# Attention and layers in one block: weight parts made in earlier passes, the layer norm's scale applied to activations

## Chip, cores and metric

The kernel runs on 1 core of one Trainium2 chip. The metric is the device time of one execution in microseconds; the median of several runs counts. PE is TensorE, ACT ScalarE, DVE VectorE, POOL GpSimd, SP SyncE.

## The reference

The input x is 8 x 512 x 256. It is normalised over its last axis to xn. Two branches follow. `s` is a causal attention of each of the 8 batches (512 tokens, one head of 256, rotated queries and keys). `g` takes the same numbers as 2 batches of 2048 tokens through two layers:

```
h = shift_token(x)                       # second half of the channels from the token before
q, k, v = split(h @ wqkv)                # 8 heads of 64
q, k = rotary_xpos(l2norm(q) * qs, l2norm(k) * ks)
x = x + local_attention(q, k, v) @ wo    # window 128, own and previous block
h = layer_norm(shift_token(x)) * ln_g + ln_b
a, gate = split(h @ w1 + b1)             # hidden 682
x = x + (a * gelu(gate)) @ w2 + b2
...
out = x + s * silu(g)
```

The cut call on 2 x 2048 tokens is seen below as 8 runs of 512 tokens in the order that the program takes them.

## The kernel before, in words

Activations of the layers stay transposed in SBUF (`xT`, channels on partitions). Products in which precision matters are made from three fp32r matmuls: operands are split in a high part (rounded to fp32r by an ACT Copy) and a low part (the rest, a subtraction on DVE or POOL), and high x high, high x low and low x high are summed in PSUM. This holds for the weights too: `wq_hi`/`wq_lo` (the layer's wqkv), `w1_hi`/`w1_lo`, `wo_hi`/`wo_lo`, `w2_hi`/`w2_lo`, made once for each layer.

The program has two blocks with an order written out by hand for each engine; semaphores tie them together.

The first block, `attention_block`, is a software pipeline of nine passes over the 8 batches (here attention pass 1 to 9; the code counts i from 0). A pass makes the front of batch i (normalise, transpose, project in tiles of 128 tokens, rotate, transpose again) among the back of batch i-1 (scores, softmax, transposes of P, values). DVE and POOL rotate: POOL multiplies with the sine table (L340, L341), DVE with the cosine table (L488) and adds (L491). In pass 9 there is only the back of the last batch. Around it the weights of layer 0 are made: `high_wqkv` and `high_w1` on ACT (L149, L154), `low_wqkv` and `low_w1` on DVE (L159, L163), wo and w2 (L169, L173, L183, L189). The layer norm's scale is folded into w1 there (`scale=gcol`), and its offset goes into the bias by `b1_products` (L197), 22 matmuls of one column each, which PE runs as 44 records. POOL makes four tables of cosines and sines with the q and k scales (L329).

The second block, `layers_block`, is a pipeline of 17 passes (layer pass 1 to 17, i from 0). Pass 1 is the attention of batch 0 in layer 0. Passes 2 to 16 make the attention of one batch and the feed-forward of the batch before; pass 9 is the turn (attention in layer 1, feed-forward in layer 0), and the weights of layer 1 are made in passes 8 and 9. Pass 17 is the last feed-forward and the output, with SiLU and transposes back. A pass runs so:

- `project` (L1245): four tiles of 128 tokens, each three chunks (q, k, v) of six 128x512 matmuls, into four PSUM banks in turn. ACT squares q and k (L876) and evacuates v (L892); DVE rotates q and k straight from PSUM into `rot` and `t2` (L1048, L1054), reduces the squares (L1058) and clamps them (L1060); ACT makes the inverse norms (L881, L883); POOL adds (L812) and scales (L819). A chunk waits for the chunk four before it to be evacuated.
- Between them the layer norm of the feed-forward: mean (L1252), difference, square, variance (L1256), Ln and Exp, product (L1144); then ACT copies the high part `fhi` (L962) and POOL subtracts the low part `flo` (L834).
- `hidden` j = 0 to 5 (L1271): products with w1, Gelu (L910), gate (L1068), high and low part of u; among them `transposes` of rot (L1293) and their evacuation, queries on ACT (L901), keys on DVE (L1124).
- `scores` for 8 units of a head pair and half a batch (L1310), masked minima on DVE (L1104), softmax on ACT (L943), scaling on POOL (L859), transposes (L1324), values (L1340); among them `down`, the products with w2 (L1281).
- `output` (L1358), then DVE adds to xT (L1222) and prepares the next layer norm (L1228, L1229).

ACT changes its function table before the first Gelu and before the softmax of a pass.

Of the kernel before, what the change touches and what calls it, by code (L numbers as in the profile page):

```python
# [7 lines left out]
ALU = mybir.AluOpType  # L8
# [60 lines left out]
class Weights:  # L69
# [4 lines left out]
    def __init__(self, ctx, nc, io):  # L74
# [17 lines left out]
        self.b1raw = sb("b1raw", [P, LAYERS, W1T])  # L92
# [5 lines left out]
        names = ("wq_in0 wq_in1 w1_in small tabs w1pad w2pad wo_in wo_hi wo_lo w2_in w2_hi w2_lo b1pad wq_hi wq_lo w1_hi w1_lo b1_ps b1_sb").split()  # L98
# [23 lines left out]
    def load_small(self, sp, scl, scls):  # L122
# [3 lines left out]
        for l in range(LAYERS):  # L126
# [11 lines left out]
            for s in range(2):  # L138
                full = b1[s * HID:s * HID + HFULL * P].rearrange("(j p) -> p j", p=P)
                sp.dma_start(self.b1raw[:, l, s * HFULL:(s + 1) * HFULL], full, allow_slow_non_contiguous=True).then_inc(small, 16)  # L140
                rest = b1[s * HID + HFULL * P:(s + 1) * HID].rearrange("(p j) -> p j", j=1)
                sp.dma_start(self.b1raw[s * GATE0:s * GATE0 + HREM, l, 2 * HFULL:W1T], rest, allow_slow_non_contiguous=True).then_inc(small, 16)
# [4 lines left out]
    def high_wqkv(self, act, layer, stage, k):  # L147
        act.wait_ge(self.S[f"wq_in{k}"], 16 * (layer + 1))
        act.activation(self.wq_hi[:, k, :], stage[:, k, :], ACT.Copy).then_inc(self.S["wq_hi"], 1)  # L149

    def high_w1(self, act, layer, stage, k):
        act.wait_ge(self.S["w1_in"], 64 * (layer + 1))
        act.wait_ge(self.S["small"], self.SMALL)
# [3 lines left out]
    def low_wqkv(self, dve, layer, stage, k):  # L157
        dve.wait_ge(self.S["wq_hi"], KD * layer + k + 1)
        dve.tensor_tensor(self.wq_lo[:, k, :], stage[:, k, :], self.wq_hi[:, k, :].bitcast(F32), ALU.subtract).then_inc(self.S["wq_lo"], 1)  # L159

    def low_w1(self, dve, layer, stage, k):
        dve.wait_ge(self.S["w1_hi"], KD * layer + k + 1)
        dve.scalar_tensor_tensor(out=self.w1_lo[:, k, :], in0=stage[:, k, :], scalar=self.gcol[:, layer, k:k + 1],  # L163
                                 in1=self.w1_hi[:, k, :].bitcast(F32), op0=ALU.mult, op1=ALU.subtract).then_inc(self.S["w1_lo"], 1)

# [26 lines left out]
    def b1_products(self, pe, layer, stage, ps):  # L192
        pe.wait_ge(self.S["w1_in"], 64 * (layer + 1))
        pe.wait_ge(self.S["small"], self.SMALL)
        for j in range(W1T):
            for k in range(KD):
# [1320 lines left out]
```

## Time and profile before

| | us |
|---|---|
| median of 3 runs | 1464.26 |
| lowest, highest | 1463.81, 1464.95 |
| the profiled execution | 1466.16 |
| its span | 1464.4 |
| granted TensorE clock, mean share of full | 0.983 |

| engine | busy us | share |
|---|---|---|
| PE | 1397.7 | 95% |
| PE weight load | 1066.0 | 73% |
| DVE | 961.4 | 66% |
| ACT | 853.1 | 58% |
| POOL | 754.2 | 52% |

A row of the timeline gives the start, the time until its end, the engine, the line, the operation with the tiles written and read, and in brackets how long the engine had been idle and what ended that. Matmuls overlap: the distance between two starts is what one costs.

### The profile page before, as it was taken

How to read it: one execution, taken by the hardware profiler on the slowest of the kernel's cores; microseconds unless marked ns; L12 is line 12 of the kernel's file. 1: busy time of each engine (PE TensorE's matmuls, PEld its weight loads, DVE VectorE, ACT ScalarE, POOL GpSimd, SP SyncE). 2: the span in 40 equal slices, each digit the busy share in tenths (PEclk: the TensorE clock that was granted, in tenths of full speed). 3: DMA queues.
4: the chain of work that ended last, by engine and by line, in shares of the span. 5: the costliest groups of instructions: out<-in, count | busy, mean ns of one | idle time of the engine just before them, and what ended most of it. 6: DMA issues, size and time to landing. Idle time of an engine off the chain costs nothing.

```text
span 1464.4 us, 24262 instructions
## 1 busy us (share of the span) xinstructions
PE 1397.7 (95%) x7828; PEld 1066.0 (73%) x7828; DVE 961.4 (66%) x2664; ACT 853.1 (58%) x2175; POOL 754.2 (52%) x514
## 2 busy tenths in 40 slices
PE   5999978999999999999999999999999999999987
PEld 5778766677777777777776767777777777777766
DVE  5767657666666666667576767676766666666666
ACT  3555555564646465656566574747474747565763
POOL 2333336383837373737474643747373738383810
PEclk9999989999999999999999999999999999999998
DMA  7111020000000000000001010000000000000037
GB/s 213 30 57 52 20 68 1 1 1 1 0 0 0 0 0 0 0 0 0 0 1 46 14 59 1 1 0 0 0 0 0 0 0 0 0 0 0 0 106 238
DMA packets 35239, 33.28 MB, mean 23 GB/s; under 512 B 8364, under 2 KB 32896, under 8 KB 35200
## 3 DMA queue, kind: packets, MB, share of 16 engines
q1 hardware_dynamic: 35200, 32.79, 7.0%
q8 instruction: 21, 0.34, 0.1%
q14 instruction: 18, 0.15, 0.0%
HBM read 24.39 MB, written 8.39 MB: 22 GB/s over the span
## 4 chain that ended last, share of the span: by engine, by line
PE 72%; ACT 6%; issue 3%; DVE 1%; POOL 1%; DMA 1%; ACTq 0%; SPq 0%; DVEq 0%; POOLq 0%
PE l_psF L1271 9%; PE l_ring L1245 9%; PE l_psP L1245 9%; PE l_ring L1271 7%; PE l_ring L1340 7%; PE l_psP L1324 7%; PE l_psF L1358 6%; PE l_psS L1281 5%; ACT l_att L943 4%; PE l_psS L1293 4%; PE l_psF L1310 4%; PE l_ring L1281 2%; PE l_psS L1310 2%; PE l_psF L1252 1%; PE l_psF L1256 1%
## 5 line engine op out<-in xcount | busy, mean ns | idle before, releaser
L812 POOL TENSOR_TENSOR l_att<-l_att 128x1024 f32<-128x1024 f32 x64 | 154.1, 2408 | 322.6 <-DVE l_att L1054 322.6
L859 POOL TENSOR_TENSOR l_att<-l_att,l_rinv 128x1024 f32<-128x1024 f32 x64 | 121.2, 1894 | 66.9 <-DVE l_rinv L1111 66.0
L923 ACT ACTIVATE l_att<-l_psP 128x384 f32<-128x384 f32 (+1 forms) x128 | 70.2, 548 | 130.5 <-PE l_psP L1324 130.5
L828 POOL TENSOR_TENSOR l_u_lo<-l_att,l_u_hi 128x512 fp32r<-128x512 f32 x90 | 115.4, 1291 | 58.2 <-ACT l_u_hi L918 58.2
L1116 DVE COPY l_att<-l_psP 128x384 f32<-128x384 f32 (+1 forms) x128 | 78.8, 616 | 85.5 <-PE l_psP L1324 85.2
L1324 PE MATMUL l_psP<-ident,l_att 128*128 128x128 f32 x896 | 125.2, 280 | 2.2 <-DVE l_att L1116 1.5
L1324 PEld LDWEIGHTS l_psP<-ident,l_att 128*128 128x128 f32 x896 | 99.2, 142 | 32.1 <-issue 30.0
L819 POOL TENSOR_TENSOR l_att<-l_att,l_rn 128x1024 f32<-128x1024 f32 x64 | 121.6, 1913 | 0.0
L943 ACT ACTIVATE l_att<-l_psF,l_nb 128x256 f32<-128x256 f32 x256 | 117.8, 483 | 0.0
L1104 DVE CUSTOM_DVE_ANT_0 l_psF<-l_psF,w_mask 128x256 f32<-128x256 f32 x256 | 101.0, 455 | 24.2 <-issue 24.2
L1340 PE MATMUL l_ring<-l_att 128*64 128x256 f32 (+1 forms) x1024 | 111.5, 360 | 1.4 <-ACT l_att L923 1.4
L943 ACT ACTIVATE l_att<-l_psS,l_nb 128x128 f32<-128x128 f32 (+1 forms) x256 | 104.6, 431 | 3.2 <-DVE l_nb L1104 2.8
L1340 PEld LDWEIGHTS l_ring<-l_att 128*64 128x64 f32 x1024 | 68.2, 137 | 51.7 <-issue 17.6
L1068 DVE SCALAR_TENSOR_TENSOR l_att<-l_psF,w_b,l_att 128x512 f32<-128x512 f32 x45 | 33.8, 750 | 108.2 <-ACT l_att L910 108.2
L1104 DVE CUSTOM_DVE_ANT_0 l_psS<-l_psS,w_mask 128x128 f32<-128x128 f32 (+1 forms) x256 | 83.4, 386 | 19.6 <-issue 19.6
L876 ACT ACTIVATE l_att<-l_ring 128x512 f32<-128x512 f32 x64 | 38.1, 596 | 96.6 <-PE l_ring L1245 96.6
L340 POOL TENSOR_TENSOR a_t<-a_raw,a_tables 128x256 f32<-128x256 f32 x32 | 29.4, 917 | 121.9 <-ACT a_raw L355 121.9
L1245 PE MATMUL l_psP<-w_wq_hi,l_hhi 128*128 128x512 f32 x192 | 87.8, 457 | 0.0
L1245 PE MATMUL l_ring<-w_wq_hi,l_hhi 128*128 128x512 f32 x192 | 77.0, 401 | 7.6 <-POOL l_hlo L823 6.6
L1271 PE MATMUL l_psF<-l_fhi,w_w_hi 128*128 128x512 f32 x192 | 80.7, 421 | 0.0
L1310 PE MATMUL l_psF<-l_att 64*128 64x256 f32 x512 | 71.5, 398 | 9.6 <-ACT l_att L943 9.3
L1058 DVE TENSOR_REDUCE l_ssq<-l_att 128x16 f32<-128x1024 f32 x64 | 77.2, 1206 | 0.0
(203 smaller groups left out, 4064.3 us busy)
## 6 DMA issues: line engine op xcount, KB each, us to landing
a_tables<-in_x SPq DMA_DIRECT2D x8, 512.0 KB, 4.2
scratch_s<-a_o SPq DMA_DIRECT2D x8, 512.0 KB, 3.0
l_att<-in_x SPq DMA_DIRECT2D x8, 512.0 KB, 8.7
l_att<-scratch_s SPq DMA_DIRECT2D x8, 512.0 KB, 9.7
out_dram<-l_att SPq DMA_DIRECT2D x7, 512.0 KB, 6.3
aw_stage<-in_wqkv SPq DMA_DIRECT2D x2, 768.0 KB, 7.5
l_att<-in_wqkv SPq DMA_DIRECT2D x2, 768.0 KB, 5.2
w_w_raw<-in_w SPq DMA_DIRECT2D x2, 640.0 KB
```

Of the source, the lines that this page charges most:

```text
L812: pool.tensor_tensor(rot[:, t, :], rot[:, t, :], t2[t % 2], ALU.add).then_inc(S["added"], 1)
L819: pool.tensor_tensor(r, r, along(rn[:, t, :], DH), ALU.mult).then_inc(S["rot_done"], 1)
L828: pool.tensor_tensor(U_lo[0:rows, j, :], gate_of(j, attn)[0:rows, :], U_hi[0:rows, j, :].bitcast(F32), ALU.subtract).then_inc(S["u_lo"], 1)
L859: pool.tensor_tensor(pr, pr, along(inv, 2 * P), ALU.mult).then_inc(S["p_done"], 1)
L943: last = act.activation(Pr[u % 3][:, g * 2 * P + c0:(g + 1) * 2 * P], ps[:, g * 2 * P + c0:(g + 1) * 2 * P], ACT.Exp, bias=nb[:, u % 3, g: ...
L1104: last = dve.tensor_tensor_reduce(out=block, in0=block, in1=maskT[:, c0:2 * P], scale=1.0, scalar=3e38, op0=ALU.add, op1=ALU.min, accum_ou ...
L1245: last = pe.matmul(proj_of[(3 * t + c) % 4], a[:, k, t * P:(t + 1) * P], w[:, k, c * INNER:(c + 1) * INNER], start=(m == 0), stop=(m == 3 ...
L1271: last = pe.matmul(hidden_of[j % 2][bank], w[:, k, tile * P:(tile + 1) * P], a[:, k, :], start=(m == 0), stop=(m == 3 * KD - 1))
L1281: last = pe.matmul(down_of[c], w[:, k, c * P:(c + 1) * P], u[:, k, :], start=(k == 0 and m == 0), stop=(k == HT - 1 and m == 2))
L1310: last = pe.matmul(ps[:, par * 512 + tt * 2 * P + c0:par * 512 + (tt + 1) * 2 * P], QT[rows, pair, t * P:(t + 1) * P], KT[rows, pair, max( ...
L1324: last = pe.transpose(psP[:, dst:dst + P], Pr[u % 3][:, src:src + P], ident[:, :])
L1340: last = pe.matmul(ring[pair % 2][rows, t * P:t * P + w], V[:, t, h * DH:(h + 1) * DH], PT[:, par, t * 2 * P:t * 2 * P + w], start=(t == 0 ...
```

## The change

One block holds both parts. The buffers of the attention part now lie inside those of the layers part, and the weights of layer 0 have places of their own, so that they can be made while attention still runs. In detail:

1. `wq_hi`/`wq_lo` are made in three column parts (q, k, v) instead of two row parts, for layer 0 in attention pass 7 (ACT among its softmaxes, DVE after its last rotation); the four tables on POOL move from pass 9 to the end of pass 7. `hhi`/`hlo` of the first layer batch are made in pass 8.
2. The three chunks of tile 0 of layer pass 1 stand in attention pass 9, each ahead of a set of transposes.
3. w1, wo and w2 of layer 0 are prepared inside layer pass 1; w1 is loaded behind the last write of attention. In the turn, wo is prepared among the units of the softmax, w1's low parts after the last `OT_lo`, w2's after the next layer norm's first step.
4. w1 isn't scaled any more and `b1_products` is gone: the layer norm's scale and offset are applied to the normalised activations, by two activations that write `fhi` and two that write `dF` in place (`affine`); `flo` waits for these.
5. `hidden` 0 is split: the products with `fhi` first, then the transposes, then those with `flo`. On POOL `scale` 1 stands ahead of `flo`, and on DVE the keys' evacuation ahead of the gate.

```diff
-    def high_w1(self, act, layer, stage, k):
-        act.activation(self.w1_hi[:, k, :], stage[:, k, :], ACT.Copy, scale=self.gcol[:, layer, k:k + 1]).then_inc(self.S["w1_hi"], 1)
+    def high_w1(self, act, layer, stage, k):
+        act.activation(self.w1_hi[:, k, :], stage[:, k, :], ACT.Copy).then_inc(self.S["w1_hi"], 1)
...
-    def b1_products(self, pe, layer, stage, ps):
...
+        def prepare(i, part):
+            if isinstance(i, int) and i == B - 2:
+                W.high_wqkv(act, 0, stage_q, part)
+            if isinstance(i, int) and i == B - 1 and part == 2:
+                first_high(act)
...
+            if isinstance(i, int) and i == B - 2:
+                for c in range(3):
+                    W.low_wqkv(dve, 0, stage_q, c)
...
+            if isinstance(i, int) and i == B - 2:
+                layer_tables()
+            if isinstance(i, int) and i == B - 1:
+                first_low(pool)
...
+    def first_projection(pe, c):
+        pe.wait_ge(C.a_proj, 2 * TT * B)
+        chunk(pe, 0, 0, c, 0)
...
                 def high_f():
                     ge(act, S["hn_done"], i)
-                    act.activation(fhi[:, :, :], dF, ACT.Copy).then_inc(S["f_hi"], 1)
+                    for k in range(KD):
+                        last = act.activation(fhi[:, k, :], dF[:, k], ACT.Identity, scale=W.gcol[:, lf, k:k + 1], bias=W.bcol[:, lf, k:k + 1])
+                    last.then_inc(S["f_hi"], 1)
+                def affine():
+                    for k in range(KD):
+                        last = act.activation(dF[:, k], dF[:, k], ACT.Identity, scale=W.gcol[:, lf, k:k + 1], bias=W.bcol[:, lf, k:k + 1])
+                    last.then_inc(S["affine_done"], 1)
...
                     if ffn:
-                        hidden(i, j, attn)
+                        if j == 0:
+                            hidden(i, j, attn, ("hi",))
                     if attn and j < TT:
                         transposes(i, j)
+                    if ffn and j == 0:
+                        hidden(i, j, attn, ("lo",))
```

The order of the instructions at three places follows. First PE in attention pass 9; `l_ring` and `l_psP` are the banks that both parts now share, L799 is a chunk's matmul, L638 the transposes of P, L647 the values. Before:

```order
L618 MATMUL a_psS<-a_qk 128x512
L619 MATMUL a_psS<-a_mask,identb 128x128
L626 MATMUL a_psP<-ident,a_p 128x128 [waits a_pT_sb,a_exp_done]
L626 MATMUL a_psP<-ident,a_p 128x128 x2
L635 MATMUL a_psO<-a_v,a_pt 128x256 [waits a_o_sb,a_proj_sb,a_pT_sb]
```

Now:

```order
L630 MATMUL l_psS<-a_qk 128x512
L631 MATMUL l_psS<-a_mask,identb 128x128
L799 MATMUL l_ring<-w_wq_hi,l_hhi 128x512 [waits w_wq_lo,a_proj_sb]
L799 MATMUL l_ring<-w_wq_lo,l_hhi 128x512
L799 MATMUL l_ring<-w_wq_hi,l_hlo 128x512
...
L638 MATMUL l_psF<-ident,a_p 128x128 [waits a_pT_sb,a_exp_done]
L638 MATMUL l_psF<-ident,a_p 128x128 x2
L647 MATMUL l_psP<-a_v,a_pt 128x256 [waits a_o_sb,a_proj_sb,a_pT_sb]
```

A chunk now stands between the scores and the transposes, and two more stand ahead of later ones.

Second, DVE from the end of attention pass 7 on. L512 and L515 are the last rotation, L161 the low parts of wqkv, L520 the maxima of the next pass and L505 `hlo` of its batch:

```order
L512 TENSOR_TENSOR a_rot<-a_raw,a_tables 128x512 [waits a_proj_sb]
L515 TENSOR_TENSOR a_rot<-a_rot,a_t_64 128x512 [waits a_t2_done,a_t1_done]
L161 TENSOR_TENSOR w_wq_lo<-aw_stage,w_wq_hi 128x2x512 [waits w_wq_hi] x3
L520 TENSOR_REDUCE a_nb<-l_psS 128x1 [waits a_s_ps]
L505 TENSOR_TENSOR a_hlo<-l_ring,a_hhi 128x512 [waits a_xT_hi,a_xT_ps]
L505 TENSOR_TENSOR a_hlo<-l_ring,a_hhi 128x512 [waits a_xT_hi]
```

Before, L491 (the same addition) was followed by L496 (the same maxima) at once, and the two subtractions of L159 stood at the end of pass 9.

Third, ACT in layer passes 2 to 16, at the third evacuation of v. Before:

```order
L892 ACTIVATE l_att<-l_ring 128x512 [waits l_proj_ps]
L962 ACTIVATE l_fhi<-l_ffn 128x1024 [waits l_hn_done]
L41 ISA
L876 ACTIVATE l_att<-l_ring 128x512 [waits l_ssq_done,l_proj_ps]
L881 ACTIVATE l_lnq<-l_lnq 128x16 [waits l_clamped]
```

Now:

```order
L927 ACTIVATE l_att<-l_ring 128x512 [waits l_proj_ps]
L998 ACTIVATE l_fhi<-l_ffn,w_b,w_g 128x512 [waits l_hn_done]
L998 ACTIVATE l_fhi<-l_ffn,w_b,w_g 128x512
L1003 ACTIVATE l_ffn<-l_ffn,w_b,w_g 128x512 x2
L42 ISA
L911 ACTIVATE l_att<-l_ring 128x512 [waits l_ssq_done,l_proj_ps]
```

Four activations with two operands per partition (`w_g`, `w_b`) stand where one stood, ahead of the last tile's first square (L876, now L911).

## Rows read from the trace of the kernel before

**Rows 1.** The profile's page, busy time of each engine (us, share, instructions).
```profile
PE 1397.7 (95%) x7828; PEld 1066.0 (73%) x7828; DVE 961.4 (66%) x2664; ACT 853.1 (58%) x2175; POOL 754.2 (52%) x514
```

**Rows 2.** Timeline (start, us, engine, line, operation), PE between the two blocks.
```profile
203.50 6.70 PE L197 MATMUL a_psT<-w_b,a_tables 128*128 128x1 f32 x44
...
216.76 0.76 PE L1245 MATMUL l_ring<-w_wq_hi,l_hhi 128*128 128x512 f32 x1 [6.55 <-POOL l_hlo L823]
...
235.14 1.03 PE L1293 MATMUL l_psS<-ident,l_att 128*128 128x128 f32 x8
```

**Rows 3.** Timeline, VectorE, first and last row of the rotations of layer pass 1.
```profile
220.32 0.69 DVE L1048 TENSOR_TENSOR l_att<-l_ring,w_cos 128x512 f32<-128x512 f32 x1 [6.77 <-ACT l_att L876]
...
237.08 0.19 DVE L1060 TENSOR_REDUCE l_lnq<-l_ssq 128x16 f32<-128x32 f32 x1
```

**Rows 4.** Timeline, VectorE, first and last row of one rotation, third layer pass.
```profile
368.76 0.68 DVE L1048 TENSOR_TENSOR l_att<-l_psP,w_cos 128x512 f32<-128x512 f32 x1
...
372.53 0.19 DVE L1060 TENSOR_REDUCE l_lnq<-l_ssq 128x16 f32<-128x32 f32 x1
```

**Rows 5.** Timeline, VectorE, the maxima at the start of the eighth attention pass.
```profile
170.49 0.29 DVE L496 TENSOR_REDUCE a_nb<-a_psS 128x1 f32<-128x128 f32 x1 [4.37 <-PE a_psS L619]
```

**Rows 6.** Timeline, VectorE and GpSimd, with and without the other beside it.
```profile
165.43 0.69 DVE L491 TENSOR_TENSOR a_rot<-a_rot,a_t 128x512 f32<-128x512 f32 x1
...
187.67 1.66 DVE L491 TENSOR_TENSOR a_rot<-a_rot,a_t 128x512 f32<-128x512 f32 x1
...
190.43 1.28 POOL L329 TENSOR_TENSOR w_cos<-w_cos,a_scl 128x512 f32<-128x512 f32 x1
...
208.77 1.22 DVE L173 TENSOR_TENSOR w_wo_lo<-w_wo_raw,w_wo_hi 128x1024 fp32r<-128x1024 f32 x1
...
845.22 2.03 DVE L173 TENSOR_TENSOR w_wo_lo<-w_wo_raw,w_wo_hi 128x1024 fp32r<-128x1024 f32 x1
```

**Rows 7.** Timeline, PE, first scores of layer pass 1.
```profile
245.01 0.93 PE L1310 MATMUL l_psS<-l_att 64*128 64x128 f32 x8 [0.88 <-DVE l_att L1124]
```

**Rows 8.** Timeline, PE, last down products and what follows, passes 9 and 16.
```profile
872.33 0.48 PE L1281 MATMUL l_psS<-l_u_hi,w_w_hi 128*128 128x512 f32 x1
...
891.16 0.49 PE L1245 MATMUL l_ring<-w_wq_hi,l_hhi 128*128 128x512 f32 x1
...
1405.34 0.48 PE L1281 MATMUL l_psS<-l_u_hi,w_w_hi 128*128 128x512 f32 x1
...
1414.69 0.60 PE L1350 MATMUL l_psP<-ident,xT 128*128 128x128 f32 x4
```

**Rows 9.** Timeline, PE and VectorE, around the turn, and PE in pass 3.
```profile
397.98 0.93 PE L1310 MATMUL l_psS<-l_att 64*128 64x128 f32 x8 [0.41 <-ACT l_att L943]
...
804.81 0.50 PE L1245 MATMUL l_ring<-w_wq_hi,l_hhi 128*128 128x512 f32 x1 [1.02 <-DVE w_wq_lo L159]
...
849.79 0.93 PE L1310 MATMUL l_psS<-l_att 64*128 64x128 f32 x8 [2.45 <-ACT l_att L943]
...
889.01 1.82 DVE L189 TENSOR_TENSOR w_w_lo<-w_w_raw,w_w_hi 128x1280 fp32r<-128x1280 f32 x2 [0.77 <-ACT w_w_hi L183]
```

**Rows 10.** Timeline, ScalarE, layer norm and first Gelu of layer pass 3.
```profile
370.08 1.05 ACT L962 ACTIVATE l_fhi<-l_ffn 128x1024 fp32r<-128x1024 f32 x1
...
371.03 0.58 ACT L876 ACTIVATE l_att<-l_ring 128x512 f32<-128x512 f32 x1
...
378.47 0.69 ACT L910 ACTIVATE l_att<-l_psF,w_b 128x512 f32<-128x512 f32 x1
...
379.05 0.59 ACT L901 ACTIVATE l_att<-l_psS 128x512 f32<-128x512 f32 x1
```

**Rows 11.** Waits (engine, line, releaser: total us, times, longest), TensorE's weight loads.
```profile
PEld l_psF L1271 <- POOL l_flo L834: 5.4, 15, 0.4
```

**Rows 12.** Timeline, PE, second transposes of pass 3, and the last pass.
```profile
380.24 1.07 PE L1293 MATMUL l_psS<-ident,l_att 128*128 128x128 f32 x8
...
1429.81 1.09 PE L1350 MATMUL l_psP<-ident,xT 128*128 128x128 f32 x4 [3.13 <-ACT xT L928]
```

More of the change, by code:

```diff
@@ L1 @@
+import math
 from contextlib import ExitStack
@@ L97, in __init__ @@
         self.maskT = sb("mask", [P, 2 * P], BF16)
-        names = ("wq_in0 wq_in1 w1_in small tabs w1pad w2pad wo_in wo_hi wo_lo w2_in w2_hi w2_lo b1pad wq_hi wq_lo w1_hi w1_lo b1_ps b1_sb").split()
+        names = ("wq_in0 wq_in1 w1_in small tabs w1pad w2pad wo_in wo_hi wo_lo w2_in w2_hi w2_lo b1pad wq_hi wq_lo w1_hi w1_lo").split()
         self.S = {n: ctx.enter_context(nc.semaphore("w_" + n)) for n in names}
@@ L144, with high_wqkv @@
     SMALL = 16 * (1 + LAYERS * (2 + 2 * 3 + 3 + 4))
-    def high_wqkv(self, act, layer, stage, k):
-        act.wait_ge(self.S[f"wq_in{k}"], 16 * (layer + 1))
-        act.activation(self.wq_hi[:, k, :], stage[:, k, :], ACT.Copy).then_inc(self.S["wq_hi"], 1)
+    def high_wqkv(self, act, layer, stage, c):
+        for k in range(KD):
+            act.wait_ge(self.S[f"wq_in{k}"], 16 * (layer + 1))
+        cols = slice(c * INNER, (c + 1) * INNER)
+        act.activation(self.wq_hi[:, :, cols], stage[:, :, cols], ACT.Copy).then_inc(self.S["wq_hi"], 1)
@@ L190, in low_w2 @@
         last.then_inc(self.S["w2_lo"], 1)
-    def b1_products(self, pe, layer, stage, ps):
[L193 to L196, printed above, removed]
-                last = pe.matmul(ps[:, j:j + 1], stage[:, k, j * P:(j + 1) * P], self.bcol[:, layer, k:k + 1], start=(k == 0), stop=(k == KD - 1))
-        last.then_inc(self.S["b1_ps"], 1)
-    def b1_columns(self, dve, layer, ps):
-        dve.wait_ge(self.S["b1_ps"], layer + 1)
-        dve.tensor_tensor(self.b1col[:, layer, :], ps[:, 0:W1T], self.b1raw[:, layer, :], ALU.add).then_inc(self.S["b1_sb"], 1)
@@ L680, in layers_block, with __init__ @@
[L680 to L686 removed]
+class Shared:
+    def __init__(self, ctx, nc):
+        def sb(name, shape, dt=F32):
+            place = up32(nc.sbuf_base)
+            return place, ctx.enter_context(nc.sbuf_tensor("l_" + name, shape, dt))
         def pb(name, n=1):
             return ctx.enter_context(nc.psum_tensor("l_" + name, [P, 512 * n], F32))
[L691 to L1444 removed]
@@ L1454, in build, with _ @@
         W = Weights(ctx, nc, io)
-        attention_block(nc, ctx, io, W, xT, ident, identb, ones, epsc)
-        layers_block(nc, ctx, io, W, xT, ident, identb, ones, epsc)
+        C = Shared(ctx, nc)
+        layers, lead = layers_programs(nc, ctx, io, W, C, xT, ident, identb, ones, epsc)
+        attention = attention_programs(nc, ctx, io, W, C, xT, ident, identb, ones, epsc, *lead)
+        block = ctx.enter_context(nc.Block())
+        @block.sync
+        def _(sp):
+            attention[0](sp)
+            layers[0](sp)
+        @block.gpsimd
+        def _(pool):
+            attention[1](pool)
+            layers[1](pool)
+        @block.scalar
+        def _(act):
+            attention[2](act)
+            layers[2](act)
+        @block.vector
+        def _(dve):
+            attention[3](dve)
+            layers[3](dve)
+        @block.tensor
+        def _(pe):
+            attention[4](pe)
+            layers[4](pe)
 def shape_constants():
```

2205 lines of the change are left out of this document (1106 added, 1099 removed).

## The prediction

> **What bounds the kernel now.** I read the page first: PE is busy for 1397.7 of 1464.4 us [rows 1], so a change gains only where PE waits, runs slowly or does work that goes away. The waits of PE and the timeline of each engine then show four such places. At the seam between the two blocks PE's last attention work ends at 203.50, where 22 one-column products (44 records, 6.70 us) begin, and the first projection starts only at 216.76, after 6.55 us of idle time [rows 2]. At the turn from layer 0 to layer 1 the same products stand inside a pass. In each of the 15 passes with attention and feed-forward together PE waits for `flo`, 5.4 us in all, 0.36 us each [rows 11]. In layer pass 17 a chain of ScalarE work holds PE back. Elsewhere PE is fed.
>
> A "chunk" is six 128x512 matmuls of a projection; 12 of them take 216.76 to 235.14 [rows 2], 1.4 us each once the first slow ones are past.
>
> **1. The seam.** Between 203.50 and 216.76, 13.3 us of PE's time go [rows 2]. Into the last attention pass go three chunks, 4.2 us, of which I let some 0.2 fall into its small gaps: its last values end at about 207.5. Two evacuations of some 0.6 us (as in [rows 10]) follow, and VectorE can start the rotations at 208.7, where before it started at 220.32 [rows 3]. From there VectorE, not PE, sets the pace: four rotations took 16.95 us while PE fed them (220.32 to 237.27) [rows 3]; in a later pass one takes 3.9 us from start to end (368.76 to 372.72) [rows 4]. Three chunks lie ready, so 4 x 3.9 and 0.27 for the added memset: they end at 224.6 instead of 237.27. **Gain 12.7.** The first load of ScalarE's table and the barrier lay in the gap that I have already counted.
>
> **2. The price of moving `wq_lo` into pass 7.** Three VectorE subtractions of 1024 columns (1.22 us for one alone, [rows 6]) now follow the last rotation of attention pass 7, and GpSimd's four table products (1.28 us each, [rows 6]) start beside them, where before they stood beside the emptier last pass. VectorE was idle there for 4.37 us [rows 5], so alone they would fit: 3.5 us. But the rows show that such pairs don't run together: the same 512-column addition takes 0.69 us with GpSimd idle and 1.66 us beside a table product, and the 1024-column subtraction 2.03 us instead of 1.22 [rows 6]. In each case the surplus is about what the GpSimd instruction had still to run. Taking turns, three subtractions and the three products left over take about 7 us, and VectorE reaches the maxima of the next pass 3.7 us late (174.2 for 170.49 [rows 5]), from where the first projection of that pass hangs on it. About 3.0 reach PE; the early `hlo` on GpSimd delays the last rotation of attention pass 8 in the same way, 0.4. **Cost 3.4**, bounds 0 (no blocking) and 4.5.
>
> The Trainium skill ("SBUF — State Buffer", on the port pair that VectorE and GpSimd share) has it that a VectorE instruction with two SBUF inputs and a GpSimd instruction that reads SBUF exclude each other for whole instructions. With bandwidth merely shared, at the rows' worst ratio of 0.4, VectorE would come 2.8 us late instead of 3.7. The trace agrees with the rule: the surplus is the partner's remainder.
>
> **3. Preparing `wo` and `w1` inside the first layer pass.** ScalarE makes `w1`'s high parts (1.3 us each, scaled from [rows 10]) ahead of the first two evacuations of transposed queries, and VectorE makes three low parts (1.2, 1.6, 1.6 us, scaled from [rows 6]) between those of the keys. Before, 7.74 us lay between the last rotation (237.27) and the first scores (245.01 [rows 7]). ScalarE's 1.3 twice and VectorE's 4.4 lengthen a chain of evacuation, transposes, evacuation; with GpSimd still scaling and making the next `hlo`, VectorE is also blocked. Walked through instruction by instruction it becomes 8.9 us without blocking and 11.8 with every collision; I take 10.9. **Cost 3.2**, bounds 1.1 and 4.1. PE is idle more in this stretch than before and may run at the lower clock (1.2 GHz) for longer; from nothing to 3 us, I take 1.0. `w2`'s parts, at the end of the pass on ScalarE and GpSimd, lie beside the output projection and cost nothing; if that cover were gone they'd cost about 5 (scaled from [rows 6]). `w1` is loaded behind the last scratch write, by my walk some 6 us before it is wanted.
>
> Seam in all: 12.7 - 3.4 - 3.2 - 1.0 = **5.1**.
>
> **4. The turn.** From the last three down products to the next projection, pass 9 takes 872.33 to 891.16, 18.83 us; the same stretch of the last pass takes 1405.34 to 1414.69, 9.35 [rows 8]. The difference, **9.5**, is the products and the slow matmuls behind them, and both go. `wo`'s high and low part leave the place ahead of the softmax, where scores waited 2.45 us instead of the usual 0.41 [rows 9]; at units 4 and 5 ScalarE is idle between two evacuations, and VectorE's delay is taken up behind the down product: **gain 2.0**. The wait of 1.02 us for `wq_lo` at 804.81 [rows 9] goes, as only a third is needed first, but VectorE, which finishes no sooner, paces that projection: **0.5**. Against it, `w2_lo` (1.82 us, before in an idle place [rows 9]) now stands behind `h_ready`, ahead of the rotations of the next pass, and VectorE has no slack there until the Gelus: **cost 1.8**. `w1_lo`, now together behind the last `OT_lo`, fits its 3.2 us of waiting for the output projection: 0. Turn: 9.5 + 2.0 + 0.5 - 1.8 = **10.2**, bounds 7.5 and 11.5.
>
> **5. The affine step of the layer norm, in 16 passes.** One Copy of 1024 columns (370.08 to the next start at 371.03, 0.95 us [rows 10]) becomes four Identities of 512 with two per-partition operands each. A 512-column activation takes 0.59 without such an operand and 0.69 with one [rows 10]; so 0.78 with two, some 0.69 from start to start: 2.75 us, **1.8 more** on ScalarE, ahead of the last tile's evacuation. VectorE waits for that evacuation, the last Ln and Exp and the Gelu table wait for VectorE: by my walk the first Gelu and the first query evacuation come 0.7 later than before. That evacuation ended at 379.64 [rows 10] and PE took up the next transposes at 380.24 [rows 12]: 0.6 of slack, all used. The other side: `hidden` 0 now starts on `fhi` alone, its third on `flo` comes after eight matmuls and a set of transposes, 2.7 us later, which covers `flo`'s delay (scale 1 ahead of it, then the affine step); the 0.36 us wait goes, but PE then meets the 0.1 that it would still wait at the transposes. Per pass I take -0.1, bounds -0.3 and +0.36; x15: **-1.5**. Layer pass 17, the feed-forward alone, has no cover: ScalarE's 1.8 us lie ahead of the SiLU for which PE already waits 3.13 us [rows 12]. **Cost 1.8.**
>
> **Sum.** 5.1 + 10.2 - 1.5 - 1.8 = 12.0 us. The profiled execution took 1466.16 (span 1464.4), 1.9 more than the median of 1464.26; so 1454.2 for a run like it, 1452.3 at the median. I predict **1452.3**.
>
> **Rivals.**
> - *Covers hold* (no blocking between VectorE and GpSimd that matters). Then the costs of 2 and 3 are 0.4 and 1.1 and the clock's 0: gain 18.1, **1446.2**. For it: 4.37 us of idle time in front of the maxima. Against it: 1.66 and 2.03 us in [rows 6].
> - *`flo` alone mattered.* ScalarE's surplus stays hidden in all 15 passes and each gives back 0.36: 6.9 more than the forecast, **1445.4**. Against it: slack of 0.6 against 0.7.
> - *Slower: the affine step on the critical path.* If the 1.8 us reach PE in each of 15 passes, at the place between the third and fourth evacuation, 27 us are lost instead of 1.5: **1477.8**. It decides from 0.9 us a pass, where 15 passes eat the other terms' 13.5. For it: ScalarE and VectorE are nearly gapless there; against it: 0.6 slack and PE's 0.36 wait. A milder form, 0.7 to 1.1 a pass, ends within 0.2%.
> - *The chunks don't come early*: a late `hlo` or `wq_lo` holds PE inside the last attention pass, and the three chunks' 4.2 us return: **1456.5**. By the order `hlo` follows pass 8's products on GpSimd, well ahead of need.
>
> **Chances.** Forecast 0.55, covers hold 0.20, `flo` 0.12, chunks late 0.05, slower 0.05, mild form 0.03. A measurement of this kernel tells 0.2% (2.9 us, so 1461.3 and 1467.2) from no change. Faster: the first four, 0.92; same 0.03; slower 0.05. The range takes in the two rivals near 1445 and, above, the upper bounds of 2, 3, 5 and the clock together: **1443 to 1460**, leaving out the slower case and both far tails.
>
> **What would show it.** The seam: no one-column products, chunks between the transposes of the last attention pass, first rotation near 212 (208.7 and the 3.4 of part 2), first scores near 240. A VectorE low part of 2 us or more beside a table product at the end of pass 7. At the turn 9.4 to 11 us from the last down products to the next projection. In a middle pass: four Identities 0.7 apart, no wait of PE for `flo`, a wait of 0.1 at the second transposes, and the same length of a pass. The forecast is wrong if a middle pass becomes longer or shorter by more than 0.3 us, or if the first scores come before 236 or after 243.

## The result, and the profile after

The changed kernel takes 1461.0 us (median of 17 runs, 1456.93 to 1462.66) against 1464.03 of the kernel before (17 runs, 1462.8 to 1466.89): ratio 0.9975, 95% interval 0.9969 to 0.9982. It is faster by 3.0 us, where 12.0 were forecast (1452.3 from 1464.26), and it lies above the range's end of 1460. The forecast's direction held, its size was four times too large.

The page of the changed kernel, span and busy times (compare [rows 1]):

```profile
span 1458.5 us, 24147 instructions
PE 1386.5 (95%) x7740; PEld 1053.0 (72%) x7740; DVE 966.1 (66%) x2663; ACT 875.6 (60%) x2224; POOL 762.2 (52%) x515
```

PE lost 88 records and 11.2 us of work. ScalarE has 22.5 us more.

Timeline of the changed kernel, VectorE: the moved low parts of `wqkv` in attention pass 7, then the start of the first rotation, the end of the last, and the added low parts among the evacuations of the keys (start, us, engine, line, operation):

```profile
164.62 6.71 DVE L161 TENSOR_TENSOR w_wq_lo<-aw_stage,w_wq_hi 128x1024 fp32r<-128x1024 f32 x3
...
211.46 0.69 DVE L1095 TENSOR_TENSOR l_att<-l_ring,w_cos 128x512 f32<-128x512 f32 x1 [4.14 <-ACT l_att L911]
...
227.04 0.19 DVE L1107 TENSOR_REDUCE l_lnq<-l_ssq 128x16 f32<-128x32 f32 x1
...
227.74 2.33 DVE L173 TENSOR_TENSOR w_wo_lo<-w_wo_raw,w_wo_hi 128x1024 fp32r<-128x1024 f32 x1
...
232.21 2.97 DVE L165 TENSOR_TENSOR w_w_lo<-l_ffn,w_w_hi 128x1408 fp32r<-128x1408 f32 x1
...
235.71 2.99 DVE L165 TENSOR_TENSOR w_w_lo<-l_ffn,w_w_hi 128x1408 fp32r<-128x1408 f32 x1
```

Read in absolute times, the seam up to the first scores went as forecast: low parts 6.71 us (about 7 forecast), first rotation at 211.46 (near 212), last one done at 227.2 (228.0). But this execution was 2.2 us ahead of the first profile of the kernel before already at 35 us, so the table below compares times from a mark behind the start. The same kernel's PE after that:

```profile
229.62 1.94 PE L1341 MATMUL l_psS<-ident,l_att 128*128 128x128 f32 x8 [4.42 <-ACT l_att L936]
231.90 2.94 PE L1341 MATMUL l_psS<-ident,l_att 128*128 128x128 f32 x12 [0.33 <-POOL l_att L856]
235.93 0.63 PE L1341 MATMUL l_psS<-ident,l_att 128*128 128x128 f32 x4 [1.09 <-DVE l_att L1171]
...
265.11 3.02 PE L1388 MATMUL l_ring<-l_att 128*64 128x256 f32 x16 [1.44 <-ACT l_att L958]
```

PE waits 8.7 us in four pieces up to the first scores (2.88 of them ahead of these, which start at 239.44; 240 was forecast). The transposes behind the first wait show what such waits bring: eight take 1.94 us where eight take 1.04 at 224.17. The last row lies 26 us behind the first scores, behind three more waits (0.53, 0.74 and 1.44 us), and sixteen value matmuls take 3.02 us there instead of 1.73. The windows of the changed kernel (start:end and length, then busy us and instructions of PE, weight loads, VectorE, ScalarE and GpSimd, then the granted clock as a share of full, and the DMA's share and GB/s) say the same:

```profile
225.00:240.00 15.00, 6.28 (x30) 4.87 (x30) 12.74 (x12) 7.47 (x10) 12.22 (x5) 0.71 0.00 0
240.00:252.00 12.00, 10.72 (x52) 7.26 (x50) 7.60 (x48) 7.69 (x33) 5.12 (x5) 0.51 0.00 0
252.00:268.00 16.00, 13.30 (x103) 9.06 (x101) 8.93 (x40) 10.40 (x39) 8.91 (x7) 0.92 0.01 2
```

PE was at the lower of its two levels (1.2 GHz) from 240 to 252, while it was 89% busy: it pays for waits that are over.

A stretch at the lower clock lies further ahead too, in attention pass 8, behind a wait of 2.73 us that the late maxima bring. The window from 160 to 180 of the changed kernel, and that of its second profile:

```profile
160.00:180.00 20.00, 17.20 (x91) 13.30 (x92) 15.77 (x19) 8.95 (x21) 12.09 (x8) 0.91 0.08 27
160.00:180.00 20.00, 16.85 (x96) 13.02 (x96) 17.58 (x21) 10.63 (x23) 13.93 (x10) 1.00 0.08 27
```

In both profiles of the kernel before the clock is 1.00 there. The 1.5 us by which the second profile reaches the first scores sooner fall right behind the wait: from the scores that end it to the next transposes of P PE takes 4.52 us in the first (172.17 to 176.69) and 2.93 in the second (174.16 to 177.09).

A middle pass of the changed kernel, ScalarE (compare [rows 10]):

```profile
368.49 1.51 ACT L998 ACTIVATE l_fhi<-l_ffn,w_b,w_g 128x512 fp32r<-128x512 f32 x2
369.90 1.51 ACT L1003 ACTIVATE l_ffn<-l_ffn,w_b,w_g 128x512 f32<-128x512 f32 x2
371.32 0.58 ACT L911 ACTIVATE l_att<-l_ring 128x512 f32<-128x512 f32 x1
```

and what hangs on it: VectorE's last rotation, then ScalarE's first evacuation of queries and PE's transposes of tile 1, which wait for it (before: [rows 10] and [rows 12]):

```profile
371.93 0.69 DVE L1095 TENSOR_TENSOR l_att<-l_ring,w_cos 128x512 f32<-128x512 f32 x1 [0.81 <-ACT l_att L911]
```

```profile
378.28 0.59 ACT L936 ACTIVATE l_att<-l_psS 128x512 f32<-128x512 f32 x1
...
379.01 1.06 PE L1341 MATMUL l_psS<-ident,l_att 128*128 128x128 f32 x8 [0.38 <-ACT l_att L936]
```

Four Identities, 2.83 us from first start to the next square (2.75 forecast); VectorE starts 0.8 late; PE waits 0.38 where 0.1 was forecast. The copy of `x` into `l_ffn` that ends each pass comes every 75.11 us, before every 74.77 (357.44 to 432.21):

```profile
355.84 0.69 DVE L1286 TENSOR_SCALAR l_ffn<-xT 128x1024 f32 x1
...
430.95 0.69 DVE L1286 TENSOR_SCALAR l_ffn<-xT 128x1024 f32 x1
```

At the turn the last three down products start at 870.95 and the next projection at 880.29, 9.34 us (18.83 before [rows 8], 17.20 in the second profile of the kernel before); the scores' wait there is 0.41 (2.45 before [rows 9]):

```profile
847.82 0.93 PE L1358 MATMUL l_psS<-l_att 64*128 64x128 f32 x8 [0.41 <-ACT l_att L978]
...
870.95 0.48 PE L1329 MATMUL l_psS<-l_u_hi,w_w_hi 128*128 128x512 f32 x1
...
880.29 0.40 PE L799 MATMUL l_ring<-w_wq_hi,l_hhi 128*128 128x512 f32 x1
```

In the last pass PE's wait behind the added ScalarE work became 5.39 us ([rows 12] has 3.13):

```profile
1423.97 1.09 PE L1398 MATMUL l_psP<-ident,xT 128*128 128x128 f32 x4 [5.39 <-ACT xT L963]
```

**Where the time went.** Each kernel was profiled twice (the second profiles are the runs "before again" and "changed again" below). The marks are VectorE's copy of `x` in attention pass 2, PE's first scores, and the copy into `l_ffn` at the end of layer passes 1, 8, 10 and 16. All in us:

| stretch | before | again | changed | again | change | forecast |
|---|---|---|---|---|---|---|
| start to copy in attention pass 2 | 37.09 | 34.78 | 34.91 | 36.82 | -0.1 | 0 |
| to the first scores | 207.92 | 208.82 | 204.53 | 203.06 | -4.6 | -5.1 |
| to the end of layer pass 1 | 37.50 | 36.37 | 41.07 | 38.93 | +3.1 | 0 |
| passes 2 to 8 | 524.08 | 524.03 | 526.81 | 526.87 | +2.8 | +0.7 |
| passes 9 and 10, the turn | 161.75 | 161.59 | 151.59 | 151.60 | -10.1 | -10.0 |
| passes 11 to 16 | 448.72 | 448.66 | 450.81 | 450.81 | +2.1 | +0.6 |
| pass 17 | 47.30 | 47.21 | 48.75 | 49.60 | +1.9 | +1.8 |
| span | 1464.36 | 1461.46 | 1458.47 | 1457.69 | -4.8 | -12.0 |

The change column takes means of two. The first row is chance: how long the start takes moves by 2.3 us in one kernel and 1.9 in the other. The first profile of the kernel before had a late start, and that of the changed kernel an early one.

The mean of two flatters the second row and the third. Experiments 1, 2 and 11 leave the changed kernel as it is up to the end of layer pass 1, and they measure 204.57, 204.58 and 204.57, then 41.08, 41.04 and 41.02, as the first profile does; only the second profile has 203.06 and 38.93, and it alone has the clock at 1.00 from 160 to 180. By the four that agree the two rows are -3.8 and +4.1: together 0.3 us are lost where 5.1 were to be won. The span's change becomes -3.0, which is the difference of the medians. So of the 9.0 us by which the sum missed, 5.4 lie ahead of the end of layer pass 1 and 3.6 in the ordinary passes.

### The profile page after: what moved, and what is told of

The parts are those of the page before. It is cut to its first block, busy times and chain, and to the rows that moved or that the text cites. A ratio compares the mean times of both kernels' runs of the same rounds, so it can differ in the third digit from the quotient of the medians.

```text
span 1458.5 us, 24147 instructions
## 1 busy us (share of the span) xinstructions
PE 1386.5 (95%) x7740; PEld 1053.0 (72%) x7740; DVE 966.1 (66%) x2663; ACT 875.6 (60%) x2224; POOL 762.2 (52%) x515
## 4 chain that ended last, share of the span: by engine, by line
PE 66%; ACT 14%; DVE 10%; issue 8%; POOL 2%; DMA 0%; ACTq 0%; SPq 0%; POOLq 0%; DVEq 0%
PE l_ring L1388 7%; PE l_psP L1372 7%; PE l_ring L799 7%; PE l_psF L1318 6%; PE l_psF L1406 6%; PE l_psP L799 5%; PE l_ring L1318 5%; PE l_psS L1329 5%; PE l_psF L1358 4%; ACT l_att L978 3%; PE l_psS L1341 3%; PE l_ring L1329 2%; DVE l_att L1101 2%; PE l_psS L1358 2%; PE l_ring L612 2%
## 5 line engine op out<-in xcount | busy, mean ns | idle before, releaser
L1171 DVE COPY l_att<-l_psS 128x512 f32<-128x512 f32 x64 | 44.0, 688 | 85.6 <-PE l_psS L1341 85.6
L911 ACT ACTIVATE l_att<-l_ring 128x512 f32<-128x512 f32 x64 | 37.9, 594 | 86.0 <-PE l_ring L799 86.0
L799 PE MATMUL l_psP<-w_wq_hi,l_hhi 128*128 128x512 f32 x192 | 88.2, 459 | 0.6 <-ACT a_o L409 0.6
L1341 PE MATMUL l_psS<-ident,l_att 128*128 128x128 f32 x512 | 69.1, 279 | 11.6 <-ACT l_att L936 10.2
L1341 PEld LDWEIGHTS l_psS<-ident,l_att 128*128 128x128 f32 x512 | 60.2, 144 | 25.2 <-issue 17.9
```

Source lines behind the costliest of these rows:

```text
L799: last = pe.matmul(proj_of[(3 * t + c) % 4], a[:, k, t * P:(t + 1) * P], w[:, k, c * INNER:(c + 1) * INNER], start=(m == 0), stop=(m == 3 ...
L1341: last = pe.transpose(psS[:, j * 512 + a * P:j * 512 + (a + 1) * P], rot[:, t, j * INNER + a * P:j * INNER + (a + 1) * P], ident[:, :])
```

## The experiments

Each is timed beside the kernel before on the same chip, and the ratio is to that. The time of the changed kernel is 1461.0 or, beside the first four, 1460.8. "The mark" is VectorE's copy of `x` in attention pass 2.

**1. The square first.** ScalarE's first square of the last tile ahead of the affine step; `evacuate` with `ffn` leaves that square out.

```diff
                 high_f()
+                if attn:
+                    square_of(i, 3, 0)
                 affine()
             if attn:
-                evacuate(i, 3)
+                evacuate(i, 3, ffn)
```

> The changed kernel, but ScalarE's first square of the last projection tile stands between the two Identities that make fhi and the two of the affine step, in all 15 passes with both parts. Theory 1 (the affine step's 1.9 us delay that square, VectorE's last rotation starts 0.83 later, and PE waits 0.38 for the evacuated keys and queries of tile 0): VectorE waits about 0.3 instead of 0.81, PE's wait of 0.38 goes, and a middle pass falls from 75.12 to 74.75 us or below: 15 x 0.35 = 5 us faster than the changed kernel, about 1456. Rival (the pass is longer because hidden product 0 is split around the transposes, one more change between two kinds of matmul, and flo is now late): the pass stays at 75.1 or grows, as flo now comes 0.5 us later; 1461 to 1464.

Measured 1455.14, ratio 0.9934 (0.9922 to 0.9947). VectorE takes up the last rotation without a wait and waits 0.33 ahead of its second half; PE's wait is gone. VectorE's row:

```profile
374.93 0.69 DVE L1098 TENSOR_TENSOR l_att<-l_psP,w_cos 128x512 f32<-128x512 f32 x1 [0.33 <-ACT l_att L911]
```

A pass takes 74.74 us (the mean of passes 3 to 7). Theory 1 holds: 15 passes of 0.38 are the 5.7 us won.

**2. No affine step.**

```diff
-                for k in range(KD):
-                    last = act.activation(fhi[:, k, :], dF[:, k], ACT.Identity, scale=W.gcol[:, lf, k:k + 1], bias=W.bcol[:, lf, k:k + 1])
-                last.then_inc(S["f_hi"], 1)
+                act.activation(fhi[:, :, :], dF, ACT.Copy).then_inc(S["f_hi"], 1)
```

and nothing in place on `dF`: the kernel leaves out the layer norm's scale and offset.

> The changed kernel without the affine step of the layer norm: one Copy of 1024 columns makes fhi, nothing is done in place, scale and offset are left out of the computation. It prices ScalarE's added work. Theory 1 (ScalarE's 1.9 us are the whole of the 0.35 us a pass): a middle pass takes 74.67 to 74.77, pass 17 becomes 1.4 to 1.9 shorter, total 6.6 us faster than the changed kernel, about 1454.4. Rival (splitting hidden product 0 costs the 0.35): the pass stays at 75.1, only pass 17 gains: 1459.5.

Measured 1451.35, ratio 0.9908 (0.9893 to 0.9922), 3.0 below theory 1's figure, as the step costs more than a pass had grown by. A pass takes 74.54 us, less than before the change: the affine step costs 0.59 a pass, of which the change's other edits in a pass give back 0.23. Pass 17 takes 47.24, as before the change: its 1.5 to 2.4 us are the affine step's.

**3. The tables later.** The four table products behind the first activations' low part, in attention pass 8.

```diff
-            if isinstance(i, int) and i == B - 2:
-                layer_tables()
             if isinstance(i, int) and i == B - 1:
                 first_low(pool)
+                layer_tables()
...
+        dve.wait_ge(WS["tabs"], 2 * LAYERS)
```

> The changed kernel, but GpSimd's four table products stand behind the low part of the first activations in attention pass 8, where GpSimd was idle for 22 us, and VectorE waits for them ahead of its first layer pass. Theory 1 (VectorE and GpSimd exclude each other for whole instructions): the three low parts of wqkv take 3.5 to 3.9 us instead of 6.71 us, the maxima behind them start 2.9 earlier, and the first layer pass starts 2.5 to 3 us earlier: 1458. Rival 1 (no exclusion, the three were slow for another reason): they stay at 6.7 and the time stays at 1461. Rival 2 (the seam's gain is eaten by the clock): the low parts shorten but the first scores come less than 1 us earlier.

Measured 1455.62, ratio 0.9942 (0.9929 to 0.9955), 2.4 below the expected 1458. The three low parts:

```profile
164.57 3.49 DVE L161 TENSOR_TENSOR w_wq_lo<-aw_stage,w_wq_hi 128x1024 fp32r<-128x1024 f32 x3
```

So 3.22 of the 6.71 us were the blocking, and the addition ahead of them takes 0.69 instead of 1.66. GpSimd's products, up to 2.25 us long in pass 7, take 1.26 where VectorE leaves it alone. The first scores come 2.9 to 4.3 earlier (200.20 behind the mark, 204.53 and 203.06), and the clock from 160 to 180 is 1.00. Layer pass 1 takes 38.56 behind them instead of 41.07 or 38.93. The Trainium skill has the rule of the shared port pair ("SBUF — State Buffer", "Who interferes with whom", on VectorE with two SBUF inputs against GpSimd reads); both sides of it show here, each engine's instruction being longer beside the other's.

**4. The changed kernel again.**

> The changed kernel itself, for a second profile. Theory (between one execution and another only the stretches at the lower granted clock move): a middle pass takes 75.12 us again to 0.05, the turn and pass 17 are the same to 0.3, and any difference of the spans lies between 160 and 290 us and at the start, where the granted clock is below 1. Rival (the passes themselves differ from run to run): their length changes by more than 0.1.

Measured 1460.8, ratio 0.9974 (0.9965 to 0.9982). Passes and the turn agree to 0.06 us. Against the first profile the start is 1.9 longer, the way to the first scores 1.5 and that behind them 2.1 shorter, and pass 17 is 0.85 longer, which was not expected. In this execution the value matmuls of the row at 265.11 took 1.73:

```profile
265.04 1.73 PE L1388 MATMUL l_ring<-l_att 128*64 128x256 f32 x16 [1.43 <-ACT l_att L958]
```

**5. `wo` and `w1` prepared elsewhere.** `high_wo` and `low_wo` moved into attention pass 9; `high_w1` to units 8 and 9 and `low_w1` behind the last `OT_lo` of layer pass 1, as at the turn.

```diff
-                if attn and not ffn and j == 0:
-                    W.low_wo(dve, 0)
-                if attn and not ffn and j in (1, 2):
-                    W.low_w1(dve, 0, stage1, j - 1)
...
-            if turn:
+            if turn or attn and not ffn:
                 for k in range(KD):
-                    W.low_w1(dve, 1, stage1, k)
+                    W.low_w1(dve, 1 if turn else 0, stage1, k)
```

> The changed kernel, but nothing of wo and w1 is prepared between the rotations and the first scores of layer pass 1: wo's parts go into attention pass 9 (ScalarE behind an evacuation, VectorE at its end, where it waited 4.14 us), w1's to the end of layer pass 1, at the places that they have at the turn. Theory 1 (this work makes the 12.2 us between the last rotation and the first scores, 7.7 in the kernel before, and PE's waits there bring the lower clock): the 12.2 become 7.5 to 8, and from the first scores to the layer norm of pass 2 the loss against the kernel before (3.6 us in the first profile, 1.4 in the second) shrinks too: 5 to 8 us faster than the changed kernel, about 1455. Rival 1 (the preparation is hidden, the clock alone made the stretch long): the stretch stays above 11 us. Rival 2 (the work only moves: VectorE's two low parts of w1 hold up the additions to x at the end of pass 1): the first scores come 4.5 us earlier and 3 us of it are lost by the layer norm of pass 2.

Measured 1458.68, ratio 0.9961 (0.9947 to 0.9974): 3.7 short of theory 1. From the first key evacuation to the first scores it takes 8.2 us instead of 12.3, as theory 1 says (the scores come 4.0 earlier than the four profiles that agree have them), and the granted clock over the 12 us behind them is 0.86, where the changed kernel has 0.50; but the stretch to the end of pass 1 takes 41.71 us. Rival 2 came true as well: the low parts of `w1` held up the additions to `x`. Experiments 8 and 9 show how.

**6. The kernel before without its one-column products.** One tile's two matmuls per layer stay.

```diff
         for j in range(W1T):
-            for k in range(KD):
+            for k in range(KD) if j == 0 else ():
```

and the bias takes that one column for all.

> The kernel before, with 2 of the 22 one-column products of each layer (W1 transposed times the offset b) and the rest left out of the computation; nothing else changes. Theory (at the turn the products and the slow matmuls behind them are 9.5 us, and at the seam they stand ahead of a wait for hlo that they partly cover): the turn's stretch from the last down products to the next projection takes 9.4 to 10 us instead of 18.83, and at the seam less than 2 us are won, since PE waits for GpSimd's hlo instead: 1454. Rival (the seam's products are on the path in full, 6.7 us): 1448.

Measured 1456.77, ratio 0.995 (0.9936 to 0.9964), 7.8 us less than the kernel before beside it, 6.5 by the spans of this and of experiment 7. Nearly all of it comes at the turn: passes 9 and 10 take 154.98 instead of 161.67. From the last three down products to the next projection it takes 10.57 us, above the 9.4 to 10 expected:

```profile
871.51 0.48 PE L1281 MATMUL l_psS<-l_u_hi,w_w_hi 128*128 128x512 f32 x1
...
882.08 0.49 PE L1245 MATMUL l_ring<-w_wq_hi,l_hhi 128*128 128x512 f32 x1
```

Four of the one-column records are left in it, and a wait of 0.91 us. At the seam nothing was won, since PE's wait grew:

```profile
214.60 0.77 PE L1245 MATMUL l_ring<-w_wq_hi,l_hhi 128*128 128x512 f32 x1 [12.75 <-POOL l_hlo L823]
```

12.75 us instead of 6.55 [rows 2], and the first scores come 207.74 behind the mark (207.92 and 208.82). What the change gains at the seam comes from its earlier `wqkv` and projection, not from the products.

**7. The kernel before again.**

> The kernel before itself, for a second profile. Theory (the first profile, 1466.16, was above its median of 1464 because of where the lower clock fell around the seam): the span is 1462 to 1463, a middle pass 74.77 again, and the difference lies between 200 and 290 us or in the last 50. Rival: the passes differ.

Measured 1463.79 (ratio 0.9999, 0.999 to 1.0008), span 1461.46. A pass takes 74.75. Its span is 2.9 us shorter than the first: 2.3 at the start and 1.1 behind the first scores, with 0.9 more ahead of them. The start is outside the stretches that the theory named.

**8. Edits 1, 3 and 5 together.**

> The changed kernel with three edits together: the square ahead of the affine step (alone 5.7 us faster than the changed kernel by the medians), the table products later (alone 5.2), and wo and w1 prepared elsewhere. Theory: the three lie in different places and add up, 5.7 + 5.2 + 5: 1445. Rival (the last two both shorten the same stretch at the lower clock, and the clock's share can be won once): 1448 to 1450.

Measured 1448.36, ratio 0.9892 (0.9877 to 0.9907), at the rival's figure. Its reason is another: layer pass 1 takes 42.30 us behind the first scores. VectorE at its end:

```profile
266.01 6.48 DVE L165 TENSOR_TENSOR w_w_lo<-l_ffn,w_w_hi 128x1408 fp32r<-128x1408 f32 x2
272.41 1.27 DVE L1279 TENSOR_TENSOR xT<-xT,l_psF 128x512 f32<-128x512 f32 x2
```

Beside them GpSimd makes the low part of `w2` from 266.16 on. The output projection had ended at 268.3; the additions come at 272.4.

**9. `w1`'s low parts ahead of that.** As 8, with one part behind the last but one `OT_lo` and one behind the last, both ahead of the two casts that write zeros.

> The kernel with the three edits together, but VectorE's two low parts of w1 stand at the end of layer pass 1 behind the last but one and the last OT_lo, ahead of the two casts, where they no longer fall together on GpSimd's low part of w2. Theory (in the run before, these two parts took 6.48 us instead of 3.2 and the additions to x came at 272.41, 4 us behind the last output matmul): both take 1.6 us, the additions follow the output projection at once, and about 3.5 to 4 us are won: 1444.5. Rival (the first part delays the last OT_lo, for which PE waits): 1446 to 1447.

Measured 1447.15, ratio 0.9881 (0.9865 to 0.9896). A third of what was expected: the parts take 1.6 each and pass 1 takes 39.77 instead of 42.30 behind the first scores, but now the first cast is held until GpSimd's low part of `w2` is done (269.64). VectorE, then GpSimd:

```profile
264.65 1.62 DVE L165 TENSOR_TENSOR w_w_lo<-l_ffn,w_w_hi 128x1408 fp32r<-128x1408 f32 x1
266.19 3.74 DVE L1272 CAST l_u_hi<-l_zero 128x512 fp32r<-128x512 f32 x1
269.85 0.41 DVE L1272 CAST l_u_lo<-l_zero 128x512 fp32r<-128x512 f32 x1
...
265.47 4.17 POOL L189 TENSOR_TENSOR w_w_lo<-w_w_raw,w_w_hi 128x1536 fp32r<-128x1536 f32 x1 [8.22 <-ACT w_w_hi L183]
```

**10. PE's waits filled.** The changed kernel with transposes of the identity, written where nothing is read.

```diff
                 if attn and j < TT:
                     transposes(i, j)
+                    if not ffn:
+                        fill((38, 4, 10, 26)[j])
```

> The changed kernel with 78 transposes of the identity into an unused bank added in layer pass 1, 38, 4, 10 and 26 of them behind the transposes of tiles 0 to 3, where PE waited 4.42, 0.33, 1.09 and 2.88 us. They compute nothing and keep PE at work. Theory (PE's waits bring the lower clock, and the lower clock costs the changed kernel up to 3.6 us from the first scores to the layer norm of pass 2): the granted clock stays at 1 through the stretch, the first scores come within 0.7 us of where they came, the layer norm of pass 2 41.1 - 3.5 = 37.5 us behind them instead of 41.1, or 38.9 in the second profile: 1 to 3 us faster, 1458 to 1459.5. Rival (the lower clock follows from something before, the dense projection ahead of the wait): the clock falls as it did, the fillers run slowly and delay the scores: 1462 to 1465.

Measured 1458.02, ratio 0.9952 (0.9938 to 0.9965). Windows as above:

```profile
225.00:240.00 15.00, 12.86 (x114) 11.91 (x112) 12.49 (x14) 8.26 (x12) 14.59 (x6) 1.00 0.00 1
240.00:252.00 12.00, 9.27 (x65) 6.38 (x66) 8.40 (x51) 8.79 (x38) 5.89 (x6) 0.86 0.00 0
```

The clock stays at 1.00 up to 240 and falls only in part behind it (PE waits 1.73 and 0.89 us for the softmax there). The first scores lie 204.12 behind the mark, nearly where they were, and pass 1 takes 37.46 us behind them instead of 41.07 or 38.93: as long as the kernel before takes (36.37 and 37.50). The only edit is work for a PE that had none, so the lower clock makes 2.5 us of this stretch by the mean of two (40.0) and 3.6 by the four profiles that agree, and the clock is low because PE waits.

**11. Hidden product 0 in one piece.**

```diff
-                if ffn and j == 0:
-                    hidden(i, j, attn, ("hi",))
-                elif ffn:
+                if ffn:
                     hidden(i, j, attn)
```

> The changed kernel with hidden product 0 in one piece ahead of the transposes of tile 0, as before the change; the affine step stays. Theory (PE then waits about 0.35 us for flo, but what holds a pass is the evacuation of tile 0, which does not move): a middle pass takes 75.1 to 75.3 us, 1461 to 1463. Rival (the split costs what the pass has grown): 74.8, 1456.

Measured 1460.85, ratio 0.9962 (0.9948 to 0.9976); a pass takes 75.14. The split neither costs nor gains while the evacuation of tile 0 holds the pass.

**12. The best of them.** As 9, the casts ahead of `w1`'s first low part, and 28, 8, 8 and 8 filling transposes.

> The kernel with the square first, the tables later, wo prepared in attention pass 9 and w1 spread over the end of layer pass 1, with two more edits: VectorE's two casts there stand ahead of w1's first low part (in the run before, the first cast took 3.74 us beside GpSimd's low part of w2, 0.42 alone), and 28, 8, 8 and 8 transposes of the identity into an unused bank fill PE's waits behind the transposes of tiles 0 to 3. Theory (the cast was held for the rest of GpSimd's instruction, and PE's waits bring the lower clock): the casts take 0.42 each and 2 to 3 us are won, the granted clock stays above 0.9 from 219 to 240 and another 1 to 1.5 us are won: 1443 to 1444. Rival 1 (the next instruction with two SBUF inputs is held instead, so the casts' place doesn't matter): 1446. Rival 2 (the fillers delay the scores as much as the clock gives): 1445.

Measured 1441.59, ratio 0.9851 (0.9834 to 0.9867), better than expected and 1.2% below the changed kernel (0.9851 against 0.9975). Against experiment 9 the first scores come 1.0 us earlier and pass 1 is 2.8 shorter behind them; the two edits were not tried apart. The granted clock is 1.00 from 225 to 268, and the casts take 0.42 each:

```profile
259.65 0.42 DVE L1263 CAST l_u_hi<-l_zero 128x512 fp32r<-128x512 f32 x1
259.98 0.42 DVE L1263 CAST l_u_lo<-l_zero 128x512 fp32r<-128x512 f32 x1
```

## Why the prediction failed, point by point

**Part 5, passes 2 to 16: a step that failed.** The forecast had 0.1 us lost in a pass, at most 0.3; the table has 0.38, 4.9 us over the 13 passes outside the turn where 1.3 were forecast. ScalarE's 1.8 more were right (1.88). Two readings were not. The slack was not 0.6: the evacuation ended at 379.64 and PE started at 380.24 before the change, but in the changed kernel, where PE does wait for it, PE starts 0.14 behind its end (378.87 and 379.01), so that only 0.46 could be used up. And the evacuation came 0.83 later and not 0.7. The difference, 0.37, is what a pass grew by. Experiments 1, 2 and 11 show the cause: the affine work ahead of the last tile's first square, not the split. The rival of the affine step on PE's path had the mechanism, at five times its price.

The 0.36 us of [rows 11] were misread as well. They are idle time of the weight loads, during which the matmuls ahead still ran. PE's own rows in pass 3 of the kernel before:

```profile
373.35 0.40 PE L1245 MATMUL l_psP<-w_wq_hi,l_hlo 128*128 128x512 f32 x1
373.68 0.50 PE L1271 MATMUL l_psF<-l_fhi,w_w_hi 128*128 128x512 f32 x1
374.01 0.39 PE L1271 MATMUL l_psF<-l_fhi,w_w_lo 128*128 128x512 f32 x1
374.24 0.39 PE L1271 MATMUL l_psF<-l_flo,w_w_hi 128*128 128x512 f32 x1
```

Two steps of 0.33 stand there where 0.23 is usual, so 0.2 was to be won, which is what all the change's other edits in a pass give in experiment 2 (0.23). While the evacuation holds PE none of it counts: PE only waits longer.

**Parts 1 and 2, the seam to the first scores: near the forecast in the mean of two (-4.6 for -5.1), short of it in the four profiles that agree (-3.8).** The blocking of the low parts was 3.2 us against 3.5 (7 less 3.5), as forecast. But moving the tables beside them cost 4.4 us up to the first scores (204.57 to 200.20 in experiment 3), not 3.4: PE's wait behind the late maxima is followed by the stretch at the lower clock between 160 and 180, in which the changed kernel's second profile, without it, is 1.5 us faster. The forecast had no such term. Experiment 3 shows that the whole cost was avoidable.

**Part 3: the other step that failed.** The way from the last rotation to the first scores took 12.2 us where 10.9 were forecast (11.8 with every collision). For the lower clock the forecast had 1.0 us, bounds 0 and 3; it measured 3.1 us by the mean of two and 4.1 by the four that agree, all of it behind the first scores. The waits were foreseen, but their price is paid later, in matmuls that nothing holds up. Experiment 10 shows it. The Trainium skill ("TensorE: Matmul & The Clock Gate", "Part 1: The HAM clock gate") ties the clock to how busy PE has been and says that the number of slow matmuls varies from run to run; the rows at 265 of the two profiles agree.

**Part 4, the turn: right in sum (-10.1 for -10.0, both with two passes' affine step), not in its largest term.** Without the affine step's 0.38 twice the gain is 10.8. The products and the matmuls behind them are 6.7 of it, where the forecast had 9.5 (experiment 6). The 18.83 us of [rows 8] were one execution's: the second profile of the kernel before has 17.20 in the same place, and both have 161.6 to 161.8 for the two passes. The other 4.1 are the moved preparation and the rest of experiment 6's products, for which the forecast had 0.7 net. Against experiment 6 the changed kernel's pass 9 is 4.8 shorter: 0.65 up to the first scores behind `wq_lo`, 2.04 at the wait for the softmax (2.45 to 0.41, 2.0 forecast for `wo`), 0.9 from there to the last down products and 1.2 behind them. Pass 10, with `w2_lo` and the affine step, is 1.4 longer. That the terms came out as one sum was luck.

**Pass 17: right**, +1.9 for +1.8.

**The measure.** The sum was made against one execution at 1466.16, 2.1 above the median of 17, whose excess lay at the start and behind the seam. Spans of two profiles each differ by 4.8, the medians by 3.0 here and 4.1 beside experiments 1 to 4. The runs of the changed kernel spread over 5.7 us. The five below 1460 have a mean granted clock of 0.987 to 0.990, the twelve above 0.984 to 0.987; what sets it from run to run stays open.

The rival "covers hold" fell with experiment 3, "`flo` alone mattered" with the 0.38 us wait; the chunks did come early.

## What to carry to other kernels

Slack is measured from the end of the releasing instruction plus the time that its release takes in a row where the waiting engine really waits; and idle time of weight loads is not idle time of matmuls. An error in a pass is multiplied by the number of passes: 0.3 us came to 3.6 here, more than the whole gain of 3.0. Where a change makes PE wait in one place, count the lower clock in the stretch behind it too. Check a reading in more than one execution before it goes into a sum, and where VectorE and GpSimd both read SBUF, give each its own idle place.

## What the runs showed that was not expected

A VectorE cast with one SBUF input (one column repeated, 512 written) took 3.74 us beside a GpSimd subtraction, until 0.3 us behind its end, and 0.42 alone (experiments 9 and 12). The Trainium skill ("SBUF — State Buffer", "Who interferes with whom") counts copies and casts in a two-port mode among those that contend; the trace agrees, as far as the 0.42 us for 512 columns, where an instruction with two inputs takes 0.69, are that mode. And cheap filler on PE can pay: 78 transposes of no use made the changed kernel 3 us faster.
